# Routing weights of an expert layer spread over the partitions through DRAM, paired score products, and new orders

**Trace summary.** The page is one execution under the profiler, slowest core; times in us unless marked ns, Lnnn a source line. Parts: engine busy times, 40 slices in busy tenths (PEclk is TensorE's granted clock), DMA queues, the critical chain, the costliest instruction groups (busy, mean ns, idle before and its releaser), DMA issues.

```text
span 245.9 us, 3383 instructions; the slowest of 8 cores (236.9 to 245.9 us)
## 1 busy us (share of the span) xinstructions
PE 228.6 (93%) x1171; PEld 161.5 (66%) x1171; DVE 170.5 (69%) x452; ACT 95.3 (39%) x186; POOL 35.1 (14%) x37
## 2 busy tenths in 40 slices
PE   8949999999999995999999999998989999689995
PEld 3527888877889863788988878773456543443453
DVE  1672878896513546655476869649987999878980
ACT  2486373447102114581234753434233503136221
POOL 1436201316004002220401010001002000011000
PEclk9986999999955586799799999999999999799999
DMA  6998000000000000000000000000000000000000
GB/s 108 273 326 267 15 0 0 1 3 0 4 0 0 0 0 0 0 3 0 4 0 0 0 4 0 1 3 0 0 0 0 3 0 0 0 1 3 0 21 21
DMA packets 3642, 6.52 MB, mean 27 GB/s; under 512 B 366, under 2 KB 2188, under 8 KB 3626
## 3 DMA queue, kind: packets, MB, share of 16 engines
q1 hardware_dynamic: 3626, 6.31, 9.0%
HBM read 6.05 MB, written 0.26 MB: 26 GB/s over the span
## 4 chain that ended last, share of the span: by engine, by line
PE 63%; DVE 24%; ACT 4%; issue 4%; DMA 2%; POOL 1%; SPq 1%; ACTq 0%; DVEq 0%; POOLq 0%
PE bank L537 14%; PE bank L74 8%; PE bank L75 7%; PE bank L76 7%; PE bank L487 6%; PE bank L762 4%; PE bank L735 3%; DMA X<-in_x 2%; PE bank L639 2%; PE bank L1161 2%; DVE diff_products L1278 2%; PE bank L474 2%; DVE diff_products L1324 1%; DVE fp_h_v L869 1%; DVE diff_scores L1286 1%
## 5 line engine op out<-in xcount | busy, mean ns | idle before, releaser
L495 ACT ACTIVATE moe_gelu<-bank,small 128x256 f32<-128x256 f32 x68 | 31.8, 473 | 62.5 <-PE bank L76 60.4
L1432 PE MATMUL bank<-ones 128*128 128x512 bf16 x220 | 54.3, 394 | 1.1 <-DVE moe_chosen L349 1.1
L74 PE MATMUL bank<-moe_xh,fc1h 128*128 128x256 f32 x126 | 45.8, 363 | 0.2 <-DVE moe_gated L508 0.2
L537 PE MATMUL bank<-moe_act,fc 128*128 128x256 f32 x136 | 41.5, 417 | 0.0
L508 DVE SCALAR_TENSOR_TENSOR moe_gated<-bank,small,moe_gelu 128x256 f32<-128x256 f32 x60 | 28.4, 479 | 16.5 <-ACT moe_gelu L495 16.3
L516 DVE SCALAR_TENSOR_TENSOR moe_act<-bank,small,moe_gated 128x256 f32<-128x256 f32 x60 | 28.1, 480 | 16.7 <-PE bank L487 9.0
L1432 PEld LDWEIGHTS bank<-ones 128*128 128x128 bf16 x220 | 22.2, 101 | 25.4 <-issue 4.4
L76 PE MATMUL bank<-moe_xl,fc1h 128*128 128x256 f32 x126 | 38.0, 301 | 0.0
L75 PE MATMUL bank<-moe_xh,fc1l 128*128 128x256 f32 x126 | 38.0, 301 | 0.0
L74 PEld LDWEIGHTS bank<-moe_xh,fc1h 128*128 128x128 f32 x126 | 26.5, 210 | 4.9 <-issue 1.7
L75 PEld LDWEIGHTS bank<-moe_xh,fc1l 128*128 128x128 f32 x126 | 26.5, 210 | 1.5 <-issue 0.8
(11 more groups left out here) (211 smaller groups left out, 315.5 us busy)
## 6 DMA issues: line engine op xcount, KB each, us to landing
load_fc<-in_fc1T SPq DMA_DIRECT2D x3, 512.0 KB, 11.2
fc<-in_fc2T SPq DMA_DIRECT2D x2, 384.0 KB, 11.8
ret_rope<-in_rope SPq DMA_DIRECT2D x1, 512.0 KB, 10.0
load_fc<-in_fc1T SPq DMA_DIRECT2D x1, 384.0 KB, 7.8
ret_attn_w<-in_attnW SPq DMA_DIRECT2D x1, 384.0 KB, 13.8
fp4w_gate_up<-in_wgu SPq DMA_DIRECT2D x1, 384.0 KB, 10.2
fc<-in_fc2T SPq DMA_DIRECT2D x1, 320.0 KB, 9.6
X<-in_x SPq DMA_DIRECT2D x2, 128.0 KB, 4.2
```

The costliest lines, as they stand in the source:

```text
L74: pe.matmul(out, w_hi, x_hi, start=start, stop=False)
L495: act.activation(self.GS[:, g % self.GATES, :], self.gx_bank[g % 2][:, 0:CN], ACT.Gelu, bias=self.env.b1[:, i, 1:2]).then_inc(self.gelu_do ...
L537: pe.matmul(y, env.fc2[:, i * P:(i + 1) * P], self.A[:, g % self.ACTS, :], start=(i == 0), stop=(i == SLOTS - 1)).then_inc(self.y_step, 1)
L1432: pe.matmul(self.env.banks[bank][:, 0:4 * P].rearrange("p (k n) -> p k n", k=4), ones, ones.unsqueeze(1).to_broadcast([P, 4, P]), start=Tr ...
```

**Timings so far.**

| what | value |
|---|---|
| median of 3 runs | 246.35 us (244.1 to 259.83) |
| the profiled execution | 247.66 us, span of its slowest core 245.9 us |
| spans of the 8 cores | 236.9 to 245.9 us |
| mean granted TensorE clock of the cores | 0.914 to 0.955 |
| busy on the slowest core | TensorE 228.6, VectorE 170.5, ScalarE 95.3, GpSimd 35.1 us |
| chain that ended last, by engine | TensorE 63%, VectorE 24%, ScalarE 4%, issue 4%, DMA 2% |
| DMA | 6.52 MB, nearly all in the first 27 us |

**Computes.**

```python
x = L0_attn_X                                   # (16, 256, 128): 2 sequences a core
x = x + 0.5 * moe(layernorm(x))                 # rows 0 and 1 of the kernel (one per sequence)
x = x + retention(layernorm(x))                 # 8 heads of 16
x = x + 0.5 * moe(layernorm(x))                 # rows 2 and 3, the same weights
x = x + 0.5 * fp4_ffn(layernorm(x))
x = x + differential_attention(layernorm(x))
x = x + 0.5 * fp4_ffn(layernorm(x))

def moe(xt):                                    # 15 experts, the best 3 of a token; 2 shared slots
    scores = softmax(xt @ gate_w.T)
    topk_w, topk_idx = top_k(scores, 3)
    topk_w = topk_w / (sum(topk_w) + 1e-20)
    comb = zeros((T, 15)).at[arange(T)[:, None], topk_idx].add(topk_w)
    h = einsum('td,efd->etf', xt, fc1_w) + fc1_b
    xh, g = h[..., :128], h[..., 128:]
    a = gelu(g) * xh * geglu_mult
    yexp = einsum('etf,edf->etd', a, fc2_w) + fc2_b
    y = einsum('etd,te->td', yexp, comb)
    ...                                         # + the shared expert on all tokens

def retention(X):
    scores = einsum('bhsd,bhtd->bhst', Q, K) * D   # causal, decayed
    Y = einsum('bhst,bhtv->bhsv', scores, V)
    ...
```

**Change tried.**

- In rows 1 to 3 the turned routing weights (15 x 256) are stored to a table in DRAM and read back from there in three loads of five experts, each repeated for all 128 partitions, into a new tile of 15 x 256 per partition (`WS`). `dve_weigh` reads this tile and no longer a bank. Row 0 keeps the products.
- The bank that held the weights is used as a third bank for gate and up from row 1 on; gelu buffers go from 3 to 4, buffers before the weighing from 3 to 6.
- `pe_score` forms two head groups in one go, alternating between their two banks.
- The first loads are cut into smaller parts in another order; the small parameters are split into two tiles, the first of them loaded from ScalarE's queue; the selection matrix is no longer loaded but made by ScalarE from 30 x 15 numbers.
- The lists of all engines are rewritten; the tail takes the second sequence first.

```diff
-FC1_PARTS = [(0, 2), (2, 5), (5, 9), (9, 13), (13, SLOTS)]
-FC2_PARTS = [(0, 5), (5, 11), (11, SLOTS)]
+FC1_PARTS = [(0, 2), (2, 4), (4, 7), (7, 11), (11, 14), (14, SLOTS)]
+FC2_PARTS = [(0, 4), (4, 8), (8, 12), (12, SLOTS)]
+SEL_PART = 5
...
         sp.dma_start(env.X[:, 0:CT, :], x[:, 0:CT, :]).then_inc(self.x_in[0], 16)
-        sp.dma_start(env.small[:, :], d["small"]).then_inc(self.small_in, 16)
         self.fc1_part(sp, 0)
+        self.fc1_part(sp, 1)
+        self.fc2_part(sp, 0)
+        sp.dma_start(env.fc2b[:, :], d["fc2b"]).then_inc(self.fc2b_in, 16)
+        self.fc1_part(sp, 2)
         sp.dma_start(env.X[:, CT:, :], x[:, CT:, :]).then_inc(self.x_in[1], 16)
...
+    def act_load(self, act):
+        act.dma_start(self.env.small[:, :], self.d["small"]).then_inc(self.small_in, 16)
...
-    def act_sel(self, act):
-        act.wait_ge(self.sel_in, 32)
-        act.activation(self.env.sel[:, :], self.sel[:, :], ACT.Copy).then_inc(self.sel_done, 1)
+    def act_sel(self, act, k):
+        a, b = SEL_PART * k, SEL_PART * (k + 1)
+        act.wait_ge(self.small_in, 16)
+        act.activation(self.env.sel[:, a:b, :],
+                       self.env.small[0:2 * E, SMALL["expert"]][:, a:b].unsqueeze(2).to_broadcast([2 * E, SEL_PART, P]),
+                       ACT.Copy).then_inc(self.sel_done, 1)
...
-    GATES, GATED, ACTS = 3, 3, 4
+    GATES, GATED, ACTS = 4, 6, 4
+    CHUNK = 5
+    CHUNKS = E // CHUNK
...
+        self.combT = self.sb("comb_turned", [E, 2, CN])
+        self.WS = self.sb("weights", [P, E, CN])
...
     def act_comb(self, act, c):
         act.wait_ge(self.c2_turned, c + 1)
...
+            wait(act, self.combT_out, 16 * (c - 2))
+            act.activation(self.combT[:, c % 2, :], self.m_bank[0:E, 0:CN], ACT.Copy).then_inc(self.comb_done, 1)
+
+    def sp_weights_out(self, sp, c):
+        sp.wait_ge(self.comb_done, c + 1)
+        sp.dma_start(self.spread[c], self.combT[:, c % 2, :]).then_inc(self.combT_out, 16)
+
+    def sp_weights_in(self, sp, c, k):
+        a, b = self.CHUNK * k, self.CHUNK * (k + 1)
+        if k == 0:
+            sp.wait_ge(self.combT_out, 16 * c)
+        if c > 1:
+            sp.wait_ge(self.a_done, E * (c - 1) + b)
+        sp.dma_start(self.WS[:, a:b, :], self.spread[c, a:b, :].unsqueeze(0).to_broadcast([P, self.CHUNK, CN]))\
+            .then_inc(self.ws_in[k], 16)
+
+    def gx(self, c, g):
+        return self.gx_banks[g % 2 if c == 0 else g % 3]
...
     def dve_weigh(self, dve, c, i):
...
-        dve.wait_ge(self.w_ready, (E + 1) // 2 * c + e // 2 + 1)
+        if c == 0:
+            dve.wait_ge(self.w_ready, e // 2 + 1)
+            weight = self.w_bank[:, e % 2 * CN:(e % 2 + 1) * CN]
+        else:
+            dve.wait_ge(self.ws_in[e // self.CHUNK], 16 * c)
+            weight = self.WS[:, e, :]
...
-    def pe_score(self, pe, c, g):
+    def pe_score(self, pe, c, p):
...
         for t in range(CT):
             cols = slice(t * P, (t + 1) * P)
-            ins = pe.matmul(bank[:, t * CN:(t + 1) * CN].rearrange("p (k n) -> p k n", k=2),
-                            self.KT[rows, cols], self.Q2[rows, :, cols], start=True, stop=True)
-        ins.then_inc(self.scored, 1)
+            for g, bank in ((2 * p, self.a_bank), (2 * p + 1, self.b_bank)):
+                rows = slice(32 * g, 32 * (g + 1))
+                ins = pe.matmul(bank[:, t * CN:(t + 1) * CN].rearrange("p (k n) -> p k n", k=2),
+                                self.KT[rows, cols], self.Q2[rows, :, cols], start=True, stop=True)
...
     def pe_program(self, pe):
...
         moe.pe_turn_comb(pe, 2)
         moe.pe_gate_up(pe, 2, 3)
         ret.pe_project(pe, 1, 0)
         ret.pe_project(pe, 1, 1)
         moe.pe_gate_up(pe, 2, 4)
         moe.pe_gate_up(pe, 2, 5)
         moe.pe_down(pe, 2, 0)
         ret.pe_turn_qk(pe, 1)
         moe.pe_down(pe, 2, 1)
         ret.pe_values(pe, 1)
         moe.pe_gate_up(pe, 2, 6)
         ret.pe_state(pe, 1)
         moe.pe_gate_up(pe, 2, 7)
         moe.pe_gate_up(pe, 2, 8)
         ret.pe_score(pe, 1, 0)
         moe.pe_down(pe, 2, 2)
...
     def sp_program(self, sp):
...
+        for c in range(1, 2 * BATCH):
+            self.moe.sp_weights_out(sp, c)
+            for k in range(self.moe.CHUNKS):
+                self.moe.sp_weights_in(sp, c, k)
```

More of the change, by code:

```diff
@@ L41, with columns @@
 TIE_UP = 1.0 + 2.0 ** -22
-FC1_PARTS = [(0, 2), (2, 5), (5, 9), (9, 13), (13, SLOTS)]
-FC2_PARTS = [(0, 5), (5, 11), (11, SLOTS)]
[L48 to L53, removed]
+FC1_PARTS = [(0, 2), (2, 4), (4, 7), (7, 11), (11, 14), (14, SLOTS)]
+FC2_PARTS = [(0, 4), (4, 8), (8, 12), (12, SLOTS)]
+SEL_PART = 5
+def columns(*widths):
+    at, out = 0, {}
+    for name, n in widths:
+        out[name] = slice(at, at + n)
+        at += n
+    return out
+SMALL = columns(("ident", P), ("gateT", E), ("b1", 2 * SLOTS), ("mult", SLOTS), ("sfc2b", 1), ("expert", E))
+LATER = columns(("even", 2), ("ln", 2), ("lam", 4 * SD), ("gn", 2 * P))
 def wait(eng, sem, value):
@@ L260, in dve_lambda_products @@
     def dve_lambda_products(self, dve):
-        lam = self.env.small[:, SMALL["lam"]].rearrange("p (k d) -> p k d", d=SD)
-        dve.wait_ge(self.small_in, 16)
+        lam = self.env.later[:, LATER["lam"]].rearrange("p (k d) -> p k d", d=SD)
+        dve.wait_ge(self.later_in, 16)
         dve.tensor_tensor(self.lp[:, :, :], lam[:, 0:2, :], lam[:, 2:4, :], ALU.mult).then_inc(self.lam_step, 1)
@@ L275, in dve_attention_params @@
         dve.tensor_tensor(self.ld[:, :], self.le[:, 1:2], self.le[:, 0:1], ALU.subtract)
-        dve.tensor_scalar(self.lnwb[:, :], env.small[:, SMALL["ln"]], 1.0 - LAMBDA_INIT, None, ALU.mult)\
+        dve.tensor_scalar(self.lnwb[:, :], env.later[:, LATER["ln"]], 1.0 - LAMBDA_INIT, None, ALU.mult)\
             .then_inc(self.lam_step, 1)
@@ L301, in __init__ @@
         self.XT = self.sb("xt", [P, 2, CN])
-        self.comb2 = self.sb("comb2", [2 * E, 2, CN], F32R)
+        self.comb2 = self.sb("comb2", [2 * E, CN], F32R)
+        self.combT = self.sb("comb_turned", [E, 2, CN])
+        self.WS = self.sb("weights", [P, E, CN])
+        self.combT_out = self.sem("comb_written")
+        self.ws_in = [self.sem(f"weights_{k}_in") for k in range(self.CHUNKS)]
         self.L = self.sb("logits", [P, CT, E + 5])
@@ L426, in dve_choose, with dve_parts @@
                           ALU.mult).then_inc(self.routed, 1)
-    def dve_parts(self, dve, c):
-        dve.wait_ge(self.routed, self.ROUTED * c + 8)
-        wait(dve, self.c2_turned, c)
+    def dve_parts(self, dve):
+        dve.wait_ge(self.routed, self.ROUTED)
         dve.tensor_copy(self.C2[:, :, 0:E], self.CB[:, :, :]).then_inc(self.c2_done, 1)
-        dve.wait_ge(self.c2_done, 2 * c + 1)
+        dve.wait_ge(self.c2_done, 1)
         dve.tensor_tensor(self.C2[:, :, E:], self.CB[:, :, :], self.C2[:, :, 0:E].bitcast(F32), ALU.subtract)\
@@ L445, in act_comb @@
         act.wait_ge(self.c2_turned, c + 1)
-        wait(act, self.y_step, SLOTS * (c - 1))
-        act.activation(self.comb2[:, c % 2, :], self.m_bank[0:2 * E, 0:CN], ACT.Copy).then_inc(self.comb_done, 1)
+        if c == 0:
+            act.activation(self.comb2[:, :], self.m_bank[0:2 * E, 0:CN], ACT.Copy).then_inc(self.comb_done, 1)
+        else:
+            wait(act, self.y_step, SLOTS * (c - 1))
+            wait(act, self.combT_out, 16 * (c - 2))
[13 more added lines that the diff above has]
+        return self.gx_banks[g % 2 if c == 0 else g % 3]
     def pe_gate_up(self, pe, c, i):
         g, w, r = SLOTS * c + i, 2 * P * i, c % 2
-        bank, env, load = self.gx_bank[g % 2], self.env, self.load
-        wait(pe, self.gate_done, g - 1)
+        bank, env, load = self.gx(c, g), self.env, self.load
+        wait(pe, self.gate_done, g - 1 if g < SLOTS + 3 else g - 2)
+        if g == SLOTS:
+            pe.wait_ge(self.a_done, E)
         if self.whole(c, i):
@@ L464, in pe_gate_up @@
                 pe.wait_ge(self.lo_done, c + 1)
[L465 to L470, removed]
+            for k, (a, b) in enumerate(FC1_PARTS):
+                if (c == 0 and a <= i < b) or (c == 1 and a == i):
+                    pe.wait_ge(load.fc1_lo, k + 1)
         for half, out in ((1, bank[:, 0:CN]), (0, bank[:, CN:])):
@@ L477, in pe_gate_up, with pe_weights @@
         ins.then_inc(self.gx_ready, 1)
-    def pe_weights(self, pe, c, e):
+    def pe_weights(self, pe, e):
         if e == 0:
[L482 to L485, removed]
+            pe.wait_ge(self.comb_done, 1)
+        pe.wait_ge(self.load.sel_done, min(e + 1, E - 1) // SEL_PART + 1)
+        wait(pe, self.a_done, e)
         for k in range(min(2, E - e)):
-            ins = pe.matmul(self.w_bank[:, k * CN:(k + 1) * CN], self.env.sel[:, (e + k) * P:(e + k + 1) * P],
-                            self.comb2[:, c % 2, :], start=True, stop=True)
+            ins = pe.matmul(self.w_bank[:, k * CN:(k + 1) * CN], self.env.sel[:, e + k, :],
```

(196 more changed lines are left out.)

465 lines of the change are left out of this document (204 added, 261 removed).

**Predicted.** TensorE was taken to bound the kernel where the change acts. The terms -12.4 - 2 - 1.5 - 0.5 + 3 sum to -13.4 us, so 246.35 becomes 233 us, range 225 to 241.

**Outcome.** Run time went down by 6.2%.

The kernel takes 231.06 us (median of 5 runs, 229.79 to 242.84) against 246.35 before: ratio 0.9378, 95% interval 0.9261 to 0.9494. In the run at 242.84 us the four cores of one die had a clock of 0.80; the ratio leaves it out. Measured again later beside the experiments it takes 227.74 us (4 runs, 227.43 to 228.49) against 247.08, ratio 0.9249, interval 0.9175 to 0.9323. The forecast was 233, between 225 and 241.

A forecast was written before the change was run, and what follows sets the result against it.

The forecast's parts named there:

- The products: Rows 1 to 3: 45 products copying routing weights to all partitions leave TensorE, 0.277 us each, -12.4 us.
- The clock: Granted clock, 0.68 between 60 and 100 us, may stay low longer with fewer TensorE gaps, eating several microseconds of gain.
- Paired scores: Scores of two head groups, sent alternately to different 32-row array parts, can overlap: of 6.6 us, 2 us go.
- The start: Before the first expert weights: smaller first loads and earlier useful products are worth 1.5 us.
- Late weights and friction: Routing weights read from DRAM, 8 us a row, mostly covered by other TensorE work; with order friction, +3 us in all.
- the strongest way to the other side: Eight cores reading small tables get a third of the rate: 24 us a row, +28 us, hence 258; slower 0.05.
- The tail: End of the kernel: the new order exchanges two rows and moves little, 0.5 us gained.

**Why the prediction held, and which of its terms were off.**

The main cause is the one forecast: 45 products that only copied routing weights to all partitions left an engine that stood still for only some 3 us in these rows, between rows 1 and 2. Left out of the kernel before, with its old orders and nothing else changed, they are worth 12.0 us (245.76 to 233.79); put back in pairs in the new kernel, 16.0 us (227.74 to 243.79, where the kernel before takes 247.08). All the rest of the change together is worth the 3.3 us that are left if the products are put back, and some 7 us if they are left out: the kernel before takes 0.9513 of its time without them, the kernel after 0.9217, and the difference is 3.0% of 247 us. So the removed work is 62% to 83% of the gain, by the order in which one takes the two parts. The rest goes along with the clock: with the products in place, cores with a mean clock of 0.943 took 239.3 us in the kernel before and 239.5 us in the new orders, but the new orders had more cores with a high clock.

- **The products, forecast -12.4 us.** The size came from 0.277 us of busy time each, and the run without them gave 12.0. At full clock one costs 0.22 to 0.25 us, 10.1 us in all; cores of nearly equal clock (0.955 and 0.953) differ by 10.4 us with and without them in the old orders. The remainder is the clock, low for longer on the slowest core. Busy time of overlapping products, and of a slow core, happened to hold both.
- **The clock, named as a danger ("may stay low longer when TensorE has fewer gaps") and put at nothing in the sum.** It went the other way. With the products gone TensorE has more gaps, not fewer (18.1 us busy of the 20 from 60 to 80 us on the slowest core, 20.0 before), and the clock was low for less: (1 - mean clock) x span was 21 us on the slowest core before and 8 us after. With the products back in the new kernel it was 17 us on the slowest core. Three cores of that run kept a mean of 0.992 and lost 10.1 us, the slowest lost 16.4. Less TensorE work is not all of it. Over all cores and runs the old orders had a mean clock of 0.945 with the products and 0.944 without them; the new orders had 0.968 with them and 0.978 without. So it is the new orders that go along with the higher clock, and only in them did leaving the products out raise it further. Which part of the orders does it, and by what mechanism, stays open. The Trainium skill, "TensorE: Matmul & The Clock Gate", section "What's actually happening", says that the clock is low by default and that activity releases it. The low stretch behind an idle time agrees: TensorE of the kernel before stood still for 2.8 to 4.1 us at 12 to 16 us, and on all 8 cores the clock then was 0.50 until 21 to 23 us. The other low stretch does not: from 68 to 85 us core 0 of the kernel before ran at 0.50 while TensorE was busy for all 17.00 us.
- **Could clock-friendly orders have been the gain?** Not the main part: with the new orders and the products put back the kernel gains 3.3 us of 19.3. But they are the larger part of what the products do not explain, 3.3 to 7 us, and the forecast had no term for it. Two guesses at how they do it failed: with the idle time filled and the 16-column value products spread, but the products kept, the old kernel takes 247.4 us against 245.8. Filling the gap did bring row 0's end forward by 1.3 to 2.3 us on each core, and the slowest cores lost it again from 66 us on.
- **Paired scores, forecast -2 us.** About -1.4: 5.9 to 4.5 us of busy time at nearly equal clocks (core 1). The forecast overlap of two head groups was there already where they stood side by side: in row 2 of the kernel before the head groups already stood in twos, at 1.06 us from start to start for two, which is what the new pairs take. Only the two groups that stood alone in row 1, at 1.05 and (the clock just falling) 1.3 us, had something to give.
- **The start, forecast -1.5 us.** On cores that keep their clock row 0 ends 4 us earlier (43.3 against 47.1 us); on the cores that are slowest in the end it ends where it did (47.1 against 47.4), with the clock at 0.50 from 24 to 30 us. Idle times of 1.1 and 0.9 us are left ahead of it, but on both kinds of cores, so why only some of them lose the clock is open. For the metric the start was worth nothing in that run.
- **Late weights and friction, forecast +3 us, and the strongest way to the other side, 24 us a row.** The loads land 9.0 us (median) after their issue on the slowest core, each 640 KB, three in flight at a time. A row's weights were in some 9 to 11 us after the first issue there, where 8 us were forecast from the 244 GB/s of the start, and far from the 24 us that were named as the danger. VectorE waited once, 0.9 to 3.3 us on 7 of 8 cores. With weights loaded for one row only the kernel is 0.4 to 1.8 us faster, within the noise; friction from the orders was not measured apart.
- **The tail, forecast -0.5 us**: -1.4 on a core of full clock, -0.5 on the slowest.

The sum, -13.4, missed the first measurement (-15.3) by 1.9 us and the second (-19.3) by 5.9; both misses are to the same side, since the clock was put at nothing in the sum. The terms do not add because the clock ties them: less work gave 12 us in the old orders and 16 in the new. What was not tried is the third bank alone: the new orders issue three gate and up products ahead and cannot run with two.

**What to carry to other kernels.**

Where one engine is hardly ever idle and another has a quarter of its time free, an operation that only moves data to other partitions should leave the full engine, even at 2 MB of DMA traffic for 15 KB of content, if its result is known some 10 us ahead. Price it from a stretch at full clock, start to start, and from its neighbours: alone among other products it cost 0.36 us, in a pair 0.22. Measure it from both ends, left out of the old kernel (12 us) and put back into the new (16 us): the gap between the two is what the other edits and the clock do together, and cores of equal mean clock show the work alone (10 us both times). And test an idea on the clock by the slowest core's whole span: an early gain of 1.3 to 2.3 us on all cores did not reach the end.

**What the runs showed of the hardware.**

- The granted clock fell to 0.50 at 66 to 70 us on all eight cores of the kernel before, while TensorE was busy, and stayed there for anything from 3 us (core 1) to 20 us (core 0) in one run of one program, by slices of 2 us.
- The mean granted clock over all cores and runs went with the order of TensorE's list more than with the amount of work: 0.940 and 0.945 in the old orders on two chips, 0.944 with 45 products fewer, 0.968 in the new orders with the same number of products, 0.978 without them.
- The kernel with the products back in pairs had cores of 229.3 and of 242.0 us side by side, at 0.992 and 0.929, with the same work.
- Eight cores reading a 15 KB table 128 times each from DRAM, 1.97 MB a core and row, took 4.2 to 10.6 us a load with three loads in flight.
